# Sequence pass: TensorE's program without a loop, x moved in halves, first statistics one sequence ahead, transposes moved forward

## The diff under test

TensorE's program of the tallied sequence pass is written out for all iterations; the other engines keep their loops. An iteration gets a fourth sequence e = b + 2. x is loaded and stored in two halves of four token tiles with a semaphore each: the stores follow steps 38 and 42 of POST, the loads for e are issued at steps 41 and 46. Statistics and norm of the first half of e move to steps 46 and 47. The transposes of p move from steps 4, 5, 8, 9 to 1, 2, 4, 5, the first two `zg` items from 10, 11 to 6, 7, and the `v` items about a step forward.

```diff
@@ PREP, POST @@
+EARLY = {46: [("stats", 0)], 47: [("norm", 0)]}
 PREP = {
-    0: [("stats", 0)], 1: [("stats", 1), ("norm", 0)], 4: [("turn", 0)], 5: [("turn", 1), ("norm", 1)],
-    8: [("turn", 2)], 9: [("turn", 3)], 10: [("zg", 0)], 11: [("zg", 1), ("bias", 0)], 12: [("zg", 2)],
-    13: [("zg", 3)], 14: [("route", 0)], 16: [("gate_exp", 0)], 17: [("weigh", 0)], 18: [("zturn", 0)],
+    0: [("stats", 1)], 1: [("turn", 0)], 2: [("turn", 1), ("norm", 1)], 4: [("turn", 2)], 5: [("turn", 3)],
+    6: [("zg", 0)], 7: [("zg", 1), ("bias", 0)], 12: [("zg", 2)], 13: [("zg", 3)],
+    14: [("route", 0)], 16: [("gate_exp", 0)], 17: [("weigh", 0)], 18: [("zturn", 0)],
...
-    39: [("high", 2)], 40: [("qk", 6), ("mid", 2)], 41: [("qk", 7), ("low", 2)], 42: [("high", 3)],
-    43: [("mid", 3), ("v", 0)], 44: [("low", 3)], 45: [("v", 1)], 47: [("v", 2)], TAIL: [("v", 3)],
+    39: [("high", 2)], 40: [("qk", 6), ("mid", 2)], 41: [("qk", 7), ("low", 2)], 42: [("high", 3), ("v", 0)],
+    43: [("mid", 3)], 44: [("low", 3), ("v", 1)], 46: [("v", 2)], TAIL: [("v", 3)],
 }
 POST = {
...
-    30: [("weigh", 0)], 33: [("zturn", 0)], 34: [("zturn", 1)], 35: [("y", 0)], 36: [("y", 1)], 38: [("y", 2)],
-    41: [("y", 3)], 44: [("store", 0)],
+    30: [("weigh", 0)], 33: [("zturn", 0)], 34: [("zturn", 1)], 35: [("y", 0)], 36: [("y", 1)], 38: [("store", 0), ("y", 2)],
+    41: [("y", 3)], 42: [("store", 1)],
 }
+LOAD_AT = {41: 0, 46: 1}
@@ sequence_programs @@
+    def written_out(iteration):
+
+        for b in range(-2, NB + 1):
+            iteration(*(n if 0 <= n < NB else None for n in (b, b + 1, b - 1, b + 2)))
+
     def sequences(eng, iteration, uses_a, uses_b):
-        iteration(None, 0, None)
-        iteration(0, 1, None)
+        iteration(None, None, None, 0)
+        iteration(None, 0, None, 1)
+        iteration(0, 1, None, 2)
         with eng.Fori(1, NB - 2) as b:
...
-            iteration(b, b + 1, b - 1)
+            iteration(b, b + 1, b - 1, b + 2)
@@ sync @@
-        def load(p):
-            if not isinstance(p, int) or p >= 3:
+        def load(e, h):
+            if not isinstance(e, int) or e >= 3:
 
-                sp.wait_ge(x_stored, (p - 1) * 16)
-            sp.dma_start(at(x, p % 3), dram_at(x_in, p)).then_inc(x_loaded, 16)
+                sp.wait_ge(x_stored[h], (e - 1) * 16)
+            half = slice(GT * h, GT * h + GT)
+            sp.dma_start(at(x, e % 3)[:, half, :], dram_at(x_in, e)[:, half, :]).then_inc(x_loaded[h], 16)
...
+                if e is not None and s in LOAD_AT:
+                    load(e, LOAD_AT[s])
...
             if p is not None:
-                if not isinstance(p, int) or p + 1 < NB:
-                    load(p + 1)
                 rows(p, 1)
@@ tensor @@
-        sequences(pe, iteration, bank_a, bank_b)
+        if tallied:
+            written_out(iteration)
+        else:
+            sequences(pe, iteration, bank_a, bank_b)
@@ vector (the same three lines in gpsimd) @@
+                if e is not None:
+                    for kind, k in EARLY.get(s, ()):
+                        side_item(prep, bank_a, kind, k, e)
                 if p is not None:
```

More of the change, by code:

```diff
@@ L925, in sequence_programs @@
     weights, tabled, halved = m.sem("weights"), m.sem("tabled"), m.sem("halved")
-    x_loaded, x_stored = m.sem("x_loaded"), m.sem("x_stored")
+    x_loaded, x_stored = ([m.sem(f"{name}{h}") for h in range(2)] for name in ("x_loaded", "x_stored"))
     scored = [m.sem(f"scored{p}") for p in range(2)]
@@ L961, in sequences @@
             uses_b.enter(b - 1, N_POST)
-            iteration(b, b + 1, b - 1)
+            iteration(b, b + 1, b - 1, b + 2)
         uses_a.leave(NB - 3, N_PREP)
         uses_b.leave(NB - 3, N_POST)
-        iteration(NB - 2, NB - 1, NB - 3)
-        iteration(NB - 1, None, NB - 2)
-        iteration(None, None, NB - 1)
+        iteration(NB - 2, NB - 1, NB - 3, None)
+        iteration(NB - 1, None, NB - 2, None)
+        iteration(None, None, NB - 1, None)
     def sync(sp):
@@ L973, in sync @@
             sp.wait_ge(after, 1)
-        sp.sem_inc(x_stored, 16)
+        for h in range(2):
+            sp.sem_inc(x_stored[h], 16)
         for buf, name in ((w_ag, "w_agT"), (w_base, "w_baseT"), (w_v, "w_vT"), (w_o, "w_oT")):
@@ L1053, in spread_recip, with iteration @@
                              .to_broadcast([2 * HG, HD, QC])).then_inc(rows_spread, 16)
-        def iteration(b, p, q):
+        def iteration(b, p, q, e):
             for s in range(STEPS + 1):
@@ L1064, in iteration @@
                     spread_recip(b, 0)
-                if s == 0 and isinstance(p, int) and p == 0:
-                    load(p)
+                if e is not None and s in LOAD_AT:
+                    load(e, LOAD_AT[s])
                 if b is not None and s in (HGSTEPS, 2 * HGSTEPS):
@@ L1079, in iteration @@
                 if q is not None:
-                    for kind, _ in POST.get(s, ()):
+                    for kind, h in POST.get(s, ()):
                         if kind in BANKED:
@@ L1085, in iteration @@
                             sp.wait_ge(post.free, bank_b.so_far() + 1)
-                            sp.dma_start(dram_at(x_out, q), at(x, q % 3)).then_inc(x_stored, 16)
+                            half = slice(GT * h, GT * h + GT)
+                            sp.dma_start(dram_at(x_out, q)[:, half, :], at(x, q % 3)[:, half, :]).then_inc(x_stored[h], 16)
             if p is not None:
-                if not isinstance(p, int) or p + 1 < NB:
-                    load(p + 1)
                 rows(p, 1)
         sequences(sp, iteration, Uses(), bank_b)
-        sp.wait_ge(x_stored, 16 * NB + 16)
+        for h in range(2):
+            sp.wait_ge(x_stored[h], 16 * NB + 16)
     def tensor(pe):
@@ L1374, in side_item @@
                 dve.drain()
-                if side is prep and k == 0:
-                    dve.wait_ge(x_loaded, b * 16 + 16)
+                if side is prep and k < 2:
+                    dve.wait_ge(x_loaded[k], b * 16 + 16)
                 g = k % 2
```

## What the kernel has to compute

```python
x = x + 0.5 * moe(layernorm(x), ...)      # adds nothing where every expert is over its capacity
x = x + mixer(layernorm(x), ...)          # first pass, names with t_ in the trace
x = x + 0.5 * moe(layernorm(x), ...)
# the sequence pass (s_ in the trace), for each sequence of 1024 tokens:
x = x + 0.5 * lora_experts(layernorm(x))  # zg = xn @ [lora_A | gate]; top 2; y = xn @ base_w.T + z @ lora_B
q, k, v = rope(layernorm(x) @ Wq.T), rope(layernorm(x) @ Wk.T), layernorm(x) @ Wv.T
x = x + softmax(causal(q @ k.T) / 4) @ v @ Wo.T     # 16 heads of 16
x = x + 0.5 * lora_experts(layernorm(x))
```

## The kernel as it stood

| | |
|---|---|
| median of 3 runs | 3313.62 us |
| profiled execution: time, span | 3318.64 us, 3316.9 us |
| granted TensorE clock, mean | 0.948 |
| PE busy | 2886.1 us (87%) |
| ACT, DVE, POOL busy | 1593.5 (48%), 1439.1 (43%), 957.2 us (29%) |
| DMA, mean | 78 GB/s |

### One profiled run, no edit

The page is one execution under the profiler, slowest core; times in us unless marked ns, Lnnn a source line. Parts: engine busy times, 40 slices in busy tenths (PEclk is TensorE's granted clock), DMA queues, the critical chain, the costliest instruction groups (busy, mean ns, idle before and its releaser), DMA issues.

```text
span 3316.9 us, 112957 instructions
## 1 busy us (share of the span) xinstructions
PE 2886.1 (87%) x46420; PEld 1543.6 (47%) x46420; DVE 1439.1 (43%) x5208; ACT 1593.5 (48%) x2211; POOL 957.2 (29%) x721
## 2 busy tenths in 40 slices
PE   7999989369898989898989989898989898989874
PEld 5556656224354444444444545354535353545442
DVE  4666666323353444343434434343535353525222
ACT  2332332026555555555555555555656555556550
POOL 3344343131333223231313232323231323223200
PEclk9999999689999999999999999999999999999996
DMA  2112211122323242323333242424242424232320
GB/s 81 61 53 63 63 51 51 60 82 58 101 70 105 70 106 70 95 76 90 86 80 101 65 113 57 116 53 115 62 114 58 114 54 111 60 105 64 101 61 16
DMA packets 189490, 258.00 MB, mean 78 GB/s; under 512 B 20160, under 2 KB 166720, under 8 KB 179776
## 3 DMA queue, kind: packets, MB, share of 16 engines
q1 hardware_dynamic: 188992, 250.72, 28.9%
HBM read 156.27 MB, written 84.93 MB: 73 GB/s over the span
## 4 chain that ended last, share of the span: by engine, by line
issue 25%; PE 24%; POOL 10%; DMA 8%; ACT 5%; DVE 5%; SPq 3%; DVEq 1%; POOLq 0%; ACTq 0%
PE s_post_bank L177 8%; PE s_s_tile L177 6%; PE s_prep_bank L177 5%; PE s_o_bank L1199 4%; DMA s_x<-x_mix 4%; POOL s_rest L1323 2%; ACT s_probs L1271 2%; POOL s_x L1309 2%; DMA s_den<-s_odd_num 2%; POOL s_part L1328 2%; POOL s_turned_qk L1317 1%; POOL s_turned_qk L1318 1%; SPq L1039 1%; SPq L1007 1%; DMA s_recip_rows<-recip 1%
## 5 line engine op out<-in xcount | busy, mean ns | idle before, releaser
L1271 ACT ACTIVATE s_probs<-s_s_tile 128x1024 f32<-128x1024 f32 (+3 forms) x1536 | 1161.8, 811 | 879.1 <-PE s_s_tile L177 867.1
L177 PE MATMUL s_s_tile<-s_q_rows,s_k_rows 96*32 96x512 bf16 (+3 forms) x12288 | 797.9, 337 | 147.3 <-issue 79.0
L1199 PE MATMUL s_o_bank<-s_probs,s_v 128*32 128x512 f32 (+3 forms) x6144 | 644.3, 494 | 3.9 <-ACT s_probs L1271 3.9
L177 PEld LDWEIGHTS s_s_tile<-s_q_rows,s_k_rows 96*32 96x32 bf16 x12288 | 316.9, 97 | 546.8 <-ACT s_probs L1271 291.6
L177 PE MATMUL s_s_tile<-s_identb,s_mask 128*32 128x128 bf16 x8192 | 427.6, 224 | 1.1 <-issue 1.0
L388 ACT ACTIVATE t_silu<-t_psG,t_b_ig 128x512 f32<-128x512 f32 x128 | 88.0, 687 | 376.4 <-PE t_psG L319 376.4
L177 PE MATMUL s_prep_bank<-s_prep_xnT,s_w_qk 128*32 128x512 f32 x2048 | 248.4, 605 | 21.8 <-DVE s_rope L1463 21.0
L177 PEld LDWEIGHTS s_s_tile<-s_identb,s_mask 128*32 128x32 bf16 x8192 | 233.9, 99 | 45.4 <-issue 28.1
L346 PE MATMUL t_psY<-t_w_so,t_silu 128*128 128x256 f32 x1024 | 237.7, 392 | 0.0
L319 PE MATMUL t_psG<-t_xnT,t_w_ig 128*128 128x512 f32 x512 | 227.3, 597 | 0.8 <-ACT t_xnT L379 0.8
L193 POOL TENSOR_TENSOR s_prep_var_eps<-s_prep_moments,c_eps 128x4 f32<-128x4 f32 x64 | 14.8, 231 | 736.1 <-DVE s_prep_moments L187 736.1
(11 more groups left out here) (160 smaller groups left out, 3792.7 us busy)
## 6 DMA issues: line engine op xcount, KB each, us to landing
parts<-s_part SPq DMA_DIRECT2D x192, 256.0 KB, 2.2
s_q_rows<-parts SPq DMA_DIRECT2D x96, 256.0 KB, 4.9
s_q_rows<-parts SPq DMA_DIRECT2D x160, 128.0 KB, 3.1
s_k_rows<-parts SPq DMA_DIRECT2D x48, 384.0 KB, 6.6
t_x<-x SPq DMA_DIRECT2D x32, 512.0 KB, 4.3
x_mix<-t_x_out SPq DMA_DIRECT2D x32, 512.0 KB, 3.2
s_x<-x_mix SPq DMA_DIRECT2D x16, 1024.0 KB, 7.7
s_recip_rows<-recip SPq DMA_DIRECT2D x64, 256.0 KB
```

The costliest lines, as they stand in the source:

```text
L177: last = pe.matmul(out[cols], weights[:, cols], moving, start=start, stop=stop, skip_group_check=True)
L1199: last = pe.matmul(o_bank[n % 2][32 * h:32 * h + 32, off:QC], v[:, col:col + 32], probs[:, s % 2, h, off:QC], start=(kb == 0), stop=(kb >= ...
L1271: act.activation(probs[:, s % 2, 2 * p:2 * p + 2, off:QC], s_tile[p][:, :, off:QC], ACT.Exp, scale=float(HD) ** -0.5).then_inc(exped[p], 1)
```

## Measured

Faster: a run takes 3.4% less time than it did.

| | before | after |
|---|---|---|
| median | 3313.12 us (4 runs) | 3201.32 us (4 runs, 3196.56 to 3206.55) |
| ratio | | 0.966, 95% interval 0.9636 to 0.9683 |
| profiled span | 3316.9 us | 3204.7 us |
| mean granted TensorE clock | 0.948 | 0.964 |
| PE busy | 2886.1 us | 2851.0 us |

What follows compares the result with a forecast made beforehand. TensorE was taken to bound the sequence pass. Gap 80, clock 29 and norm 30 sum to 139 us; less 20 us for ScalarE's jump leaves 119 us, so 3195 us, range 3165 to 3250 us.

Steps and rivals of the forecast that it cites:

- The gap belongs to TensorE's own loop: At each loop turn TensorE idles 6.4 us, read as its own jump back; written out, 79.9 us should vanish.
- The clock behind the gap: Matmuls behind the gap run at granted clock 0.61; at full clock 2.3 us a turn less, 29 us in all.
- TensorE's wait for the norm of x: First transpose waits 33.2 us for the norm; x loaded and normed one sequence ahead should save 30 us.
- ScalarE's own jump: ScalarE keeps its loop; its jump at the turn, if 6.4 us, makes TensorE wait: 1.5 us a turn, 20 us charged.
- The scaled attention sums: Their scaling nears the path as TensorE arrives earlier; its earlier cost of 9.8 us was left as it is.
- SyncE blocking on a stored half: SyncE, in order, holds back stores; next scores wait over 13 us a turn, about 3340 us; slower given 0.03.

## Afterwards

### Why the prediction was right, with two terms off

**The gap belongs to TensorE's own loop: right.** Waits of 79.9 us with nothing waited for stood at the loop's end, and fell to 0.7 us when TensorE's program was written out. With the loop put back alone they were 83.7 us. What TensorE does in the gap is open; that its instructions are fetched anew would fit, as its loop adds 34 to 39 packets to the instruction queue (391 to 396 against 357).

**The clock behind the gap: right in kind, too small in size.** I took 29 us for matmuls that ran at a mean granted clock of 0.61, near the 1.2 GHz level. PE's busy time fell by 35 us, and the 13 us behind the turn now run at 1.00, which is 2.4 GHz. But 35 us is what was left of a larger gain: where TensorE waited little for anything else (row loads issued later), writing out its loop took 45 us off PE's busy time. In the kernel after, the new wait described below lowers the clock again, to 0.52 over the 3.59 us behind it at one turn. That 29 and 35 lie close is partly luck.

**TensorE's wait for the norm of x: right, and larger.** I took 30 us; over the whole span that wait fell by 38 us. It comes from x being loaded and its first half normed earlier, not from the moved transposes: with these back at their old steps the wait stayed away (31.5 us over the span, against 75.1 before). The loads in halves and the earlier statistics were not tried apart.

**ScalarE's own jump, taken as 6.4 us like TensorE's and charged with 20 us: wrong.** After its last exponential ScalarE waits 5.29 us for the next score, and its jump fits in there, so at this turn it takes less than the 6.4 us assumed. TensorE's waits for exponentials grew by 6.5 us only, none of them longer than 0.6 us.

**The scaled attention sums, left at their old 9.8 us: wrong, and this is the step that failed.** TensorE's output projection waits until VectorE has scaled the sums by reciprocals that SyncE stores and spreads. That wait grew by 38.5 us over the span. TensorE reaches the output projection earlier, while the chain of reciprocals, store, spreading and scaling became longer: SyncE issues the store right behind seven loads of rows, and it lands in 7.10 us where it took 1.81. With those loads issued after the reciprocals the store took 1.79 us and the kernel 3155.22 us, 46 us less (48 by the ratios to the kernel before). The sum (119 us) came near the measured 112 because misses cancelled, and that is luck: 38.5 us of new wait for which I had nothing stand against 13.5 us charged too much for ScalarE, 8 us more from the norm and 6 us more from the clock than I took.

**The main cause of the 112 us** is that TensorE's gap at each turn (79.9 us in all) and the low clock behind it are gone, and that x was there early enough for the time to count. The two parts act together; neither gives it alone. The program without a loop, put alone into the kernel before, made it 0.3% slower (3329.31 against 3316.88 us): x was not there, and 9.8 us a turn of waiting for its norm (about 2.5 us before) took the place of the gap, with the clock again at 0.61 behind it at the turn looked at. The earlier x and the new order alone gave 60 us (3256.64 us). Only with x there early did the loop's removal give another 55 us (47 by the ratios), and without the new wait for the sums the same removal is worth 120 us (3275.42 to 3155.22 us), some 20 us of which is a second stall, almost absent without the loop. My sum added the loop's 109 us and the norm's 30 us as if each stood by itself. The total was near, but the split was not: before the change the gap and the wait for x ran side by side, and the chain that brings x (SyncE's moves, a load of 8.35 us, statistics, norm) did not pass through TensorE's gap at all.

The moved transposes and `zg` items give about 33 us (38 by the ratios) by another way than the norm: with them put back the kernel took 3234.20 us, and the wait for the sums rose from 63.0 to 96.5 us. They are work that TensorE can do while it would wait for the sums anyway.

The way to a slower kernel that I named, SyncE blocking on a stored half, did not show: TensorE's only wait for rows is one of 0.9 us (0.8 us before the change), and SyncE's list has no wait for a stored half before a load of x.

The Trainium skill, Advanced Engine Details and Errata, Control Flow Timing, gives a compare-and-branch as about 108 ns; the gap here is 6.4 us a turn, so the branch itself is not the price. The same page's section ISA Cache gives lines of 16 KB or 256 instructions, two of them. The trace of the kernel before agrees with the size: its instruction queue moved 391 packets and 6.41 MB, 16.4 KB each. No run here shows the number of lines. That the gap is the time to bring the first lines after the jump is an inference from that.

The Trainium skill, DMA: Bandwidth & Descriptors, Queues, rings and completion order, says that SyncE's transfers share one row of rings, each consumed in order. The traces fit: the small store right behind the row loads took 7.10 us, and 1.79 to 1.81 us when nothing was issued right ahead of it. They do not show the order to be the cause, since the DMA engines were also 67% busy in the 7.10 us and 6 to 7% in the others, and the spreading of the reciprocals grew from 4.27 to 7.65 us beside row loads issued after it.

### What to carry to other kernels

A gap on the busiest engine is worth its length only if nothing else ends at the same place: follow the chain to the next item behind the gap and ask whether it passes through the gap; where it does not, the wait only changes its name, and the clock falls behind it just the same. When an engine is made to come earlier, list every transfer on which it will then stand, and see what is issued just ahead of it and what moves beside it; here issuing seven loads behind one small store, and no longer just ahead of it, was worth 46 us. Work that is ready early is best put in front of such a wait.

### What was not expected of the hardware

With TensorE's program written out and nothing else changed, a wait of 8.57 us for the norm of x was followed by a granted clock of 0.61 in the next 9.5 us, as the loop's gap had been. In the kernel with the row loads at step 4 and the loop kept, TensorE stood for "issue" up to 2.7 us, 14 times, each in the output projection, and the turn looked at has 6 us of 98% DMA load just ahead of it; without the loop the same kernel had only 13.7 us of issue waits in 9 times, two of them (3.5 us) in the output projection's bank. That TensorE's instructions came late would fit here too, and is not shown.
